# One block for the queries and the feed-forward stage of a transformer layer: seven iterations in which both are issued

## The chip, the cores and the metric

One Trainium2 chip, all 8 of its cores. A core has five engines that run side by side, each taking its own instructions strictly in program order: TensorE (PE in the profile; the loading of its weights is PEld), VectorE (DVE), ScalarE (ACT), GpSimd (POOL) and SyncE (SP), which here only issues DMAs. They are tied together by semaphores: an instruction adds to one when it is done, another engine waits for a count. The metric is the device time of the slowest core in microseconds (us). Each core gets the whole input, turned so that its own two batches come first; it does the attention and feed-forward work for all 16 batches, because the batch statistics of the last part need them all, and the experts for its own two.

## The reference, cut to what matters

The input x is 16 batches of 256 tokens of 128 numbers. In order:

```
h   = layernorm(x) * (1 + ca) + sa                    # modulation rows from c and wmod
# attention with random features, 16 heads of 64:
qf  = exp(dash - diag - max over the features) + eps   # dash = h Wq proj, diag = |h Wq|^2 / 2
kf  = exp(dash - diag - max over all tokens) + eps
attn = (qf @ (kf^T v)) / (qf @ sum(kf)) @ Wo
out1 = layernorm(h + attn) * ln1_g + ln1_b
y    = layernorm(out1 + elu(out1 @ W1 + b1) @ W2 + b2) * ln2_g + ln2_b
x    = x + ga * y
h2   = layernorm(x) * (1 + cb) + sb
# experts: product keys with a batch norm of the queries, top 8 of 32 x 32, gelu, weighted sum of up rows
out  = x + gb * experts(h2)
```

## The kernel before

The program is a row of blocks. In each block every engine has its own instruction list, and a block ends when all engines have come to its end. The blocks: setup, `keys_phase` (sums over keys and values of all batches), `queries_phase` (attention output for 32 tiles of 128 tokens), `ffn_phase` (feed-forward part for 16 batches of two tiles), `fold_phase` (batch norm folded into the keys) and `experts_phase`. On-chip memory is handed out per phase: the ffn tiles are allocated only when the large attention tiles (`G`, the query weights, `hT`) are gone. No planner orders anything: each engine's list is a loop, `sweep(engine, n, lag, body)`, whose body calls the steps of a software pipeline, each for an older tile.

**Queries (L750 to L1088), n is a tile.** In iteration it, PE projects tile it in two halves (`project`, L1033 and L1035, recorded as L89 to L91), transposes the normalised features of tile it-3 (L1070) and multiplies them with the key-value matrix of its batch (L1085). DVE takes the maxima (L835), sums the offset (L847) and subtracts it (L851) for tile it; normalises tile it-2 (L858, L860, L863), which needs POOL's weighted sums (L925, L929) of that tile; and adds the attention output of tile it-4 to `h` (L870), with its statistics (L876, L881). ACT squares, takes exponentials (L975) and copies out of PSUM (L980, L1003). So the last projection stands in iteration 31, and iterations 32 to 35 hold only what is left of tiles 28 to 31. For each batch the sum is then turned into a normalised x1: POOL's deviations (L944, L946), DVE's `mean_offset` (L906) and ACT's L1019; that is done so for the first 14 batches (`EARLY`, L55), while for the last two DVE does it at the start of the next block (L1192).

**Feed-forward (L1091 to L1502), b is a batch.** Iteration it: PE transposes x1 of batch it (L1412), does the first product of batch it-1 (12 matmuls, L1384, recorded as L89 to L91), the second product of batch it-2 (L1396, L1400). ACT makes `o1` out of the transposed x1 (L1346, L1355), keeps `z` (L1329) and takes its exponential (L1336); POOL splits `o1` in high and low parts (L1287), adds the shift (L1295) and makes inverse deviations (L1277, L1279); DVE makes `hid` (L1200) of batch it-2, statistics, gating and modulation of batch it-3 (L1176, L1186, L1210, L1215) and it-4 (L1225, L1229). 28 weight blocks are transposed by PE in 7 groups of four (L1454) and copied by DVE (L1251), three groups in iteration 2, three in 3, one in 4 (`W_FIRST`, `W_EACH`, L1152). Before the loop PE sums `w2` (L1469) and DVE makes constants (L1255 to L1263). SP issues the loads of this stage at its beginning (L1484 to L1500): keys, `down`, `w_q`, `up`, gamma, beta, and a row set per batch. Covariance (L1424) and the expert activations (L1465, L1370) follow in iterations 17 to 20.

## Time and profile before

| | us |
|---|---|
| median of 3 runs (lowest, highest) | 700.56 (699.29, 702.19) |
| the profiled execution, slowest core | 698.39 |
| its span, first to last instruction, core 0 | 696.6 |
| spans of the 8 cores | 691.9 to 696.6 |
| busy: PE 591.3, DVE 553.4, POOL 467.6, ACT 374.5 | 85%, 79%, 67%, 54% |

Busy times are of core 0, the slowest. PE's ends are modelled, so that a busy PE is no PE at its peak. "Granted clock" is the share of TensorE's full 2.4 GHz that it was given: 0.50 is 1.2 GHz. Times in the rows below count from the first instruction.

### The profile page before, as it was taken

Reading aid. Unit: us, or ns where it says so; the run is one execution under the profiler, and the core shown is the slowest. Engines: PE = TensorE matmul, PEld = TensorE weight load, DVE = VectorE, ACT = ScalarE, POOL = GpSimd, SP = SyncE. Lnnn points to the kernel's source line nnn. Section 1 sums busy time; section 2 is a strip of 40 time slices with the busy share of each in tenths; the row PEclk is TensorE's granted clock in tenths of the full one; section 3 lists DMA queues with packets and bytes.
Section 4 is the critical chain, followed back from the end, with each engine's and each line's share of the span. In section 5 each row is a group of like instructions: output and inputs, shape, how many; then the busy total and the mean of one; then the engine's idle time right before and its main releaser. Section 6 shows DMA issues by size and latency. Waiting matters only on the chain. (4 is left out here: it accounts for less than half of the span.)

```text
span 696.6 us, 11937 instructions; the slowest of 8 cores (691.9 to 696.6 us)
## 1 busy us (share of the span) xinstructions
PE 591.3 (85%) x3672; PEld 465.8 (67%) x3672; DVE 553.4 (79%) x1547; ACT 374.5 (54%) x717; POOL 467.6 (67%) x554
## 2 busy tenths in 40 slices
PE   4789999999997799999999999758788877736566
PEld 4666666666664588888878888657777876224566
DVE  2467888888885899999999999826988967689964
ACT  2455667666663666576757676546766721212321
POOL 2357777776862688888888888814677735168780
PEclk9679999999999999999999999969999998555556
DMA  6400000000000201120001100042111100000000
GB/s 187 122 22 9 16 16 9 16 8 16 8 1 16 80 31 32 32 60 33 32 32 58 35 31 32 1 104 94 48 46 47 45 2 1 1 1 0 5 4 8
DMA packets 18431, 23.36 MB, mean 34 GB/s; under 512 B 2560, under 2 KB 13488, under 8 KB 18240
## 3 DMA queue, kind: packets, MB, share of 16 engines
q1 hardware_dynamic: 18368, 22.60, 11.4%
q8 instruction: 30, 0.49, 0.3%
q14 instruction: 33, 0.27, 0.1%
HBM read 22.21 MB, written 0.38 MB: 32 GB/s over the span
## 5 line engine op out<-in xcount | busy, mean ns | idle before, releaser
L925 POOL TENSOR_TENSOR qry_weigh<-qry_qf,qry_ksb 128x512 f32<-128x512 f32 x64 | 96.8, 1513 | 0.2 <-ACT qry_qf L975 0.2
L975 ACT ACTIVATE qry_qf<-qry_qf 128x512 f32<-128x512 f32 x64 | 40.4, 631 | 70.7 <-DVE qry_qf L851 69.9
L1085 PEld LDWEIGHTS qry_pO<-w_G,qry_qnT 128*128 128x128 f32 x512 | 60.9, 191 | 10.3 <-ACT qry_qnT L1003 8.8
L1085 PE MATMUL qry_pO<-w_G,qry_qnT 128*128 128x128 f32 x512 | 63.9, 278 | 3.3 <-ACT qry_qnT L1003 3.3
L573 POOL TENSOR_TENSOR key_half<-key_sq 128x256 f32<-128x256 f32 x64 | 46.9, 732 | 26.8 <-ACT key_sq L700 26.3
L929 POOL TENSOR_TENSOR qry_wsum<-qry_weigh 128x256 f32<-128x256 f32 x64 | 60.7, 948 | 5.0
L636 PE MATMUL key_pG<-key_arg,w_h 128*128 128x512 f32 x128 | 60.2, 593 | 2.3 <-ACT key_arg L706 2.3
L451 DVE TENSOR_REDUCE key_rmax<-key_pD 128x1 f32<-128x512 f32 x64 | 43.9, 686 | 18.5 <-PE key_pD L91 18.5
L863 DVE SCALAR_TENSOR_TENSOR qry_qn<-qry_qf,qry_den 128x1024 f32<-128x1024 f32 x32 | 49.7, 1552 | 1.1
L1400 PE MATMUL ffn_pX<-w_w,ffn_hid 128*128 128x128 f32 x256 | 36.8, 289 | 16.1 <-DVE ffn_hid L1200 16.1
L700 ACT ACTIVATE key_sq<-key_pK 128x512 f32<-128x512 f32 x64 | 37.9, 592 | 19.2 <-PE key_pK L91 17.5
L917 POOL TENSOR_TENSOR qry_shift<-qry_sq 128x256 f32<-128x256 f32 x32 | 23.6, 736 | 34.6 <-ACT qry_sq L965 28.2
L468 DVE TENSOR_TENSOR key_arg<-key_pD,key_diag 128x512 f32<-128x512 f32 x64 | 44.3, 692 | 2.2
L851 DVE TENSOR_TENSOR qry_qf<-qry_pD,qry_off 128x512 f32<-128x512 f32 x64 | 44.3, 692 | 2.2
L1400 PEld LDWEIGHTS ffn_pX<-w_w,ffn_hid 128*128 128x128 f32 x256 | 32.6, 199 | 18.9 <-DVE ffn_hid L1200 18.9
L835 DVE TENSOR_REDUCE qry_shift<-qry_pD 128x8 f32<-128x512 f32 x64 | 43.2, 674 | 1.1 <-PE qry_pD L91 1.1
L585 POOL TENSOR_TENSOR key_kfs<-key_arg 128x512 f32<-128x512 f32 x32 | 40.4, 1285 | 5.2 <-ACT key_arg L706 5.2
L706 ACT ACTIVATE key_arg<-key_arg,key_ncmax 128x1024 f32<-128x1024 f32 x32 | 36.6, 1146 | 9.5 <-DVE key_ncmax L504 9.4
L717 ACT ACTIVATE w_G<-key_pG 128x512 f32<-128x512 f32 x32 | 19.2, 599 | 41.5 <-PE key_pG L636 41.5
L1329 ACT ACTIVATE ffn_z<-ffn_pF,ffn_b1p 128x256 f32<-128x256 f32 x64 | 25.3, 474 | 27.8 <-PE ffn_pF L91 27.8
L847 DVE TENSOR_REDUCE qry_off<-qry_shift 128x8 f32<-128x264 f32 x64 | 35.6, 556 | 4.4 <-POOL qry_shift L917 1.4
L458 DVE TENSOR_REDUCE key_diag<-key_half 128x8 f32<-128x256 f32 x64 | 26.5, 414 | 14.3 <-POOL key_half L573 14.2
(306 smaller groups left out, 1821.8 us busy)
## 6 DMA issues: line engine op xcount, KB each, us to landing
qry_ksb<-ks_rows SPq DMA_DIRECT2D x16, 512.0 KB, 3.7
ffn_rows<-mod_rows SPq DMA_DIRECT2D x16, 256.0 KB, 3.3
w_x<-in_L_attn_x SPq DMA_DIRECT2D x4, 512.0 KB, 8.2
key_rows<-mod_rows SPq DMA_DIRECT2D x16, 128.0 KB, 2.9
w_wq<-in_L_ffn_w_q SPq DMA_DIRECT2D x1, 1024.0 KB, 11.0
w_G<-in_L_attn_Wk SPq DMA_DIRECT2D x1, 512.0 KB, 3.1
w_G<-in_L_attn_Wq SPq DMA_DIRECT2D x1, 512.0 KB, 6.2
w_G<-in_L_attn_Wv SPq DMA_DIRECT2D x1, 512.0 KB, 7.6
```

What stands on the lines that cost most here:

```text
L451: nc.vector.tensor_reduce(rmax[:, q, 2 * j + u:2 * j + u + 1], pD[u][:], AX.X, MAX).then_inc(dash_max, 1)
L468: nc.vector.tensor_tensor(arg[:, q, j, u * 512:(u + 1) * 512].rearrange("p (h m) -> p h m", m=M), pD[u][:].rearrange("p (h m) -> p h m", m ...
L573: nc.gpsimd.tensor_tensor(half[:, u, :, :], heads[:, :, 0:DH // 2], heads[:, :, DH // 2:DH], ADD).then_inc(sq_halved, 1)
L585: nc.gpsimd.tensor_tensor(kfs[:, cols], arg[:, q, 0, cols], arg[:, q, 1, cols], ADD).then_inc(kfs_ready, 1)
L636: last = nc.tensor.matmul(pG[u][:], h[:, b, j, :], arg[:, q, j, u * 512:(u + 1) * 512], start=(j == 0), stop=(j == JT - 1))
L835: nc.vector.tensor_reduce(shift[u][:, :, (DH // 2, DH)[u]], pD[u][:].rearrange("p (h m) -> p h m", m=M), AX.X, MAX).then_inc(dash_max, 1)
L851: nc.vector.tensor_tensor(heads, pD[u][:].rearrange("p (h m) -> p h m", m=M), bc(off[:, u, :], 2, M), SUB).then_inc(arg_ready, 1)
L863: nc.vector.scalar_tensor_tensor(qn[:, n % 2, :].rearrange("p (h m) -> p h m", m=M), qf[:, n % 3, :].rearrange("p (h m) -> p h m", m=M), E ...
L925: nc.gpsimd.tensor_tensor(weigh[:, cols], qf[:, n % 3, cols], ksb[:, b % 2, cols], MUL).then_inc(weighed, 1)
L929: nc.gpsimd.tensor_tensor(wsum[:, heads, 0:M // 2], parts[:, :, 0:M // 2], parts[:, :, M // 2:M], ADD).then_inc(w_halved, 1)
L1085: last = nc.tensor.matmul(pO[:, 0, 0:D], qnT[:, p, :], kv[:, b, p, :], start=(p == 0), stop=(p == PAIRS - 1))
L1400: last = nc.tensor.matmul(pX[b % 2][:, j, :], hid[:, b % 2, f, tok], w["w2"][:, f, :], start=False, stop=(f == FC - 1))
```

## The change

The queries and the feed-forward stage become one block. `two_sweeps` runs, on each engine, the queries' body up to iteration 34 on PE, 36 on POOL, 37 on DVE and 38 on ACT (`TILES` + 3, 5, 6, 7) and, from iteration 32 on, the feed-forward body for it-32 right behind it. So each engine's list has the rest of the queries first and the feed-forward iteration behind it.

```diff
+def two_sweeps(first, count, start, second, lag):
+    for it in range(start + BATCH + lag):
+        if it < count:
+            first(it, it % 2, it // 2)
+        if it >= start:
+            second(it - start)
...
-            sweep(dve, TILES, 4, body)
+            two_sweeps(body, TILES + 6, TILES, ffn_vector(dve), FFN_LAG)
-            sweep(pool, TILES, 5, body)
+            two_sweeps(body, TILES + 5, TILES, ffn_gpsimd(pool), FFN_LAG)
-            sweep(act, TILES, 3, body)
+            two_sweeps(body, TILES + 7, TILES, ffn_scalar(act), FFN_LAG)
-            sweep(pe, TILES, 3, body)
+            two_sweeps(body, TILES + 3, TILES, ffn_tensor(pe), FFN_LAG)
```

To let both stages live together, PSUM banks are shared by name (`pF` on the two `pK` banks, `pA` on the first `pD`, `pX` on the second `pD` and the first `pE`, `pB` on the second `pE`, `pXf` on `pS`, `pC` on `pO`), and the ffn tiles get fixed homes inside attention tiles that are dead by then (`later_homes`): `z`, `ez`, `hid`, the rows, `o1b`, `down`, `krow`, `w_q` and others in the slots of `G` by batch, `wqT` in `Wvo`, `o1T` and `o1s` in `hT`, `up` in the query weights.

The constants and the sum of `w2` go to the start of the queries:

```diff
@@ queries, VectorE, between the copies L823 and the wait for tot_ready L825
+            nc.vector.memset(w["mone"][:], -1.0).then_inc(consts, 1)
+            nc.vector.tensor_scalar(w["b1p"][:], w["b1"][:], 1.0, None, ADD).then_inc(consts, 1)
+            nc.vector.tensor_tensor(rb[:, 0:1], w["ln1"][:, 1:2], w["b2"][:], ADD).then_inc(consts, 1)
@@ and behind L826
+            dve.wait_ge(consts, 3)
+            nc.vector.tensor_tensor(rb[:, 1:2], rb[:, 0:1], pO[:, 1, 0:1], SUB).then_inc(consts, 1)
@@ TensorE, sum_keys, ahead of L1052
+                for f in range(FC):
+                    nc.tensor.matmul(pO[:, 1, 0:1], w["w2"][:, f, :], w["ones"][:, 0:1], start=(f == 0), stop=(f == FC - 1))
```

All 16 batches are normalised by ACT (`EARLY` is gone, L1192 is gone), and PE's turn of x1 waits for each, and at first for the last subtraction of the queries:

```diff
-            for b in range(EARLY, BATCH):
-                normalise_x1(b)
...
-                if b >= EARLY:
-                    pe.wait_ge(x1_ready, (b - EARLY + 1) * JT)
+                if b == 0:
+                    pe.wait_ge(handed["dash_read"], 2 * TILES)
+                pe.wait_ge(handed["x1_ready"], (b + 1) * JT)
```

The seven groups of transposed weights move to earlier iterations and other banks, with waits of their own:

```diff
-        W_FIRST, W_EACH, W_BANKS = 2, 3, (pC, pXf)
+        W_AT = (0, 1, 1, 1, 2, 3, 3)
+        W_BANKS = (bank_x, pXf, bank_x, pXf, pXf, bank_y, pXf)
+        W_KEPT = (0, 0, 1, 2, 4, 0, 5)
...
+                    if k == 1:
+                        pe.wait_ge(handed["kv_kept"], 2 * BATCH)
+                    if W_KEPT[k]:
+                        pe.wait_ge(w_kept, W_KEPT[k])
```

SP, behind its last `ksb` load:

```diff
+            sp.wait_ge(handed["out_ready"], 13 * JT)
...            keys, down, w_q, then the rows of batches 0 to 3
+            sp.wait_ge(handed["q_ready"], 2 * TILES)
...            up, the rows of batches 4 to 15 (each waits for an older batch), gamma, beta
```

## Rows read from the trace of the kernel before

**Rows 1.** Stretches: us, each engine's busy time (instructions), granted clock, DMA share, GB/s

```profile
400.00:440.00 40.00, 39.38 (x298) 32.24 (x298) 38.71 (x73) 27.24 (x53) 34.23 (x36) 1.00 0.07 27
444.70:458.40 13.70, 8.13 (x66) 7.26 (x64) 7.76 (x22) 5.88 (x13) 7.96 (x11) 1.00 0.00 0
458.40:484.34 25.94, 19.20 (x123) 17.82 (x124) 10.52 (x30) 13.60 (x27) 7.36 (x11) 0.74 0.48 133
484.34:568.92 84.58, 68.19 (x545) 64.71 (x544) 76.61 (x260) 53.78 (x105) 59.03 (x94) 0.98 0.15 39
```

**Rows 2.** Timeline, end of the queries: start, duration, engine, line, [idle before <- releaser]

```profile
446.51 2.05 PE L1085 MATMUL qry_pO<-w_G,qry_qnT 128*128 128x128 f32 x16 [1.80 <-ACT qry_qnT L1003]
450.50 0.70 DVE L858 TENSOR_REDUCE qry_den<-qry_wsum 128x16 f32<-128x528 f32 x1 [1.61 <-POOL qry_wsum L929]
...
454.63 2.05 PE L1085 MATMUL qry_pO<-w_G,qry_qnT 128*128 128x128 f32 x16 [0.74 <-ACT qry_qnT L1003]
456.72 0.29 DVE L870 TENSOR_TENSOR w_h<-qry_pO,w_h 128x128 f32<-128x128 f32 x1 [2.76 <-PE qry_pO L1085]
```

**Rows 3.** Timeline, start of the feed-forward block, PE and DVE

```profile
459.02 1.84 PE L1469 MATMUL ffn_pXf<-w_ones,w_w 128*128 128x1 f32 x8 [2.33 <-PEq L753]
459.02 1.11 DVE L1192 TENSOR_SCALAR w_h<-w_h,w_mv,w_rs 128x128 f32<-128x128 f32 x4 [1.46 <-PEq L753]
...
460.72 0.67 PE L1412 MATMUL ffn_pA<-w_ident,w_h 128*128 128x128 f32 x2
...
463.30 0.58 PE L89 MATMUL ffn_pF<-ffn_o1s,w_w1s_high 128*128 128x256 f32 x1 [1.91 <-POOL ffn_o1s L1287]
...
466.02 0.63 PE L1412 MATMUL ffn_pA<-w_ident,w_h 128*128 128x128 f32 x2
...
469.08 1.22 DVE L1200 SCALAR_TENSOR_TENSOR ffn_hid<-ffn_ez,ffn_z 128x1024 f32<-128x1024 f32 x1 [8.01 <-ACT ffn_ez L1336]
```

**Rows 4.** Timeline, from the first weight copies to the fifth feed-forward iteration

```profile
475.05 0.69 DVE L1251 COPY w_keysT<-ffn_pC 128x512 f32<-128x512 f32 x1 [4.74 <-PE ffn_pC L1454]
...
476.27 0.36 PE L89 MATMUL ffn_pF<-ffn_o1s,w_w1s_high 128*128 128x256 f32 x1
...
477.16 0.48 DVE L1176 BATCH_NORM_STATS2 ffn_st<-ffn_pX 128x6 f32<-128x128 f32 x2
...
477.77 0.38 PE L1412 MATMUL ffn_pA<-w_ident,w_h 128*128 128x128 f32 x2
...
479.09 1.16 PE L1400 MATMUL ffn_pX<-w_w,ffn_hid 128*128 128x128 f32 x8 [0.72 <-DVE ffn_hid L1200]
479.66 1.17 ACT L1336 ACTIVATE ffn_ez<-ffn_z,ffn_mone 128x1024 f32<-128x1024 f32 x1
...
480.31 1.06 PE L1400 MATMUL ffn_pX<-w_w,ffn_hid 128*128 128x128 f32 x8
...
484.34 0.48 DVE L1176 BATCH_NORM_STATS2 ffn_st<-ffn_pX 128x6 f32<-128x128 f32 x2
```

**Rows 5.** Stretches of 2 us around the change of blocks, columns as in rows 1

```profile
456.00:458.00 2.00, 0.69 (x7) 0.49 (x5) 0.77 (x3) 0.00 (x0) 0.27 (x2) 1.00 0.00 0
458.00:460.00 2.00, 0.98 (x5) 1.01 (x5) 0.98 (x4) 0.00 (x0) 0.66 (x1) 0.67 0.00 0
```

**Rows 6.** Timeline, start of the queries

```profile
222.20 0.27 PE L1053 MATMUL qry_pO<-w_ident,w_ksum 128*128 128x128 f32 x1
...
224.37 0.42 DVE L826 TENSOR_SCALAR qry_kst<-qry_pS 128x256 f32<-128x256 f32 x1 [0.79 <-PE qry_pS L1055]
...
224.72 0.68 DVE L835 TENSOR_REDUCE qry_shift<-qry_pD 128x8 f32<-128x512 f32 x1
```

**Rows 7.** Last `ksb` issue on SP's timeline, and its first use on POOL's

```profile
422.73 0.32 SPq L804 DMA_DIRECT2D qry_ksb<-ks_rows  x1
...
440.22 2.26 POOL L925 TENSOR_TENSOR qry_weigh<-qry_qf,qry_ksb 128x512 f32<-128x512 f32 x1
```

**Rows 8.** DMA issues, 456 to 484 us: size, median us from issue to landing

```profile
w_down<-in_L_ffn_down_embed SPq DMA_DIRECT2D x1, 512.0 KB, 11.1
```

More of the change, by code:

```diff
@@ L774, in queries_phase @@
         qnT = t.sb("qnT", [P, PAIRS, P])
-        pK = [t.ps(f"pK{u}", [P, 512]) for u in range(2)]
+        pKK = t.ps("pK", [P, 2, 512])
+        pK = [pKK[:, u, :] for u in range(2)]
         pD = [t.ps(f"pD{u}", [P, 512]) for u in range(2)]
@@ L1243, in body @@
                 hidden(it - SECOND)
+                if it == MODULATED:
+                    for k in range(2):
+                        V.memset(h2[:, k, :, D:D + 1], 1.0)
                 modulate(it - MODULATED)
@@ L1466, in body, with sync @@
                     last.then_inc(g_ready, 1)
-            for f in range(FC):
-                last = nc.tensor.matmul(pXf[:, 0, 0:1], w["w2"][:, f, :], w["ones"][:, 0:1], start=(f == 0), stop=(f == FC - 1))
-            last.then_inc(w2_summed, 1)
-            sweep(pe, BATCH, COV, body)
-        @block.sync
-        def _(sp):
+            return body
+        def sync(sp):
             def load_rows(b):
@@ L1498, in _ @@
                 sp.dma_start(dst, src).then_inc(loaded, 16)
-            for b in range(2, BATCH):
-                load_rows(b)
-            for sem, count in ((loaded_first[0], 16), (loaded_first[1], 16), (loaded, 64)):
+            for sem, count in ((loaded_first[0], 16), (loaded_first[1], 16), (loaded_q, 16), (loaded, 48)):
                 sp.wait_ge(sem, count)
+        return vector, gpsimd, scalar, tensor, sync, COV
 def fold_phase(nc, w, io):
@@ L2056, in _, with later_homes, home @@
                     scatter(it - 1)
+def later_homes(nc, w):
+    BATCH_BYTES = HM * 4
+    def home(name, offset, shape, dt=F32):
+        return nc.alloc_sbuf_tensor_at("late_" + name, shape, dt, offset=offset)
+    g = w["G_at"]
+    for name, first in (("z", 0), ("ez", 2), ("hid", 4)):
+        w[name] = home(name, g + first * BATCH_BYTES, [P, 2, FC, SEQ])
+    w["ffn_rows"] = home("rows", g + 6 * BATCH_BYTES, [P, 4, len(ROWS), D])
+    w["o1b"] = home("o1b", g + 8 * BATCH_BYTES, [P, 4, SEQ])
+    w["down"] = home("down", g + 9 * BATCH_BYTES, [P, EB, P])
+    w["krow"] = home("krow", g + 10 * BATCH_BYTES, [P, 4, P])
+    w["keysT"] = home("keysT", g + 10 * BATCH_BYTES + 4 * P * 4, [P, PH, NK, 2])
+    w["wq"] = home("wq", g + 11 * BATCH_BYTES, [P, QB * P])
+    w["downT"] = home("downT", g + 13 * BATCH_BYTES, [P, EB, P])
+    turns, own = g + 14 * BATCH_BYTES, g + 15 * BATCH_BYTES
+    for k, name in enumerate(("yc", "xn_local", "hc")):
+        w[name] = home(name, turns + k * JT * D * 4, [P, JT, D])
+    w["iota8"] = home("iota8", turns + 3 * JT * D * 4, [P, EB, HALF], F16)
+    w["bkey"] = home("bkey", turns, [1, QB * NK])
+    w["h2"] = home("h2", own, [P, 2, JT, D + 1])
+    for k, name in enumerate(("grow", "brow")):
+        w[name] = home(name, own + 2176 + k * P * 4, [QB, P])
+    w["wqT"] = home("wqT", w["Wvo_at"], [P, QB, P])
+    w["onee"] = home("onee", g, [P, 2, P, HALF], F16)
+    for name, first in (("wsum", 8), ("prod", 9), ("wlow", 10)):
+        w[name] = home(name, g + first * BATCH_BYTES, [P, EB, P])
+    at = w["hT_at"]
+    w["o1s"] = [home(f"o1s{k}", at + k * 2 * SEQ * 4, [P, 2, SEQ], F32R) for k in range(2)]
+    w["o1T"] = home("o1T", at + 4 * SEQ * 4, [P, SEQ])
+    w["act_e"] = home("act_e", at, [P, LOCAL_TILES, EB, P])
+    w["iotaE"] = home("iotaE", at + BATCH * SEQ * 4, [P, P, HALF], F16)
+    at = w["WqP_at"]
+    w["upg"] = home("upg", at, [P, LOCAL, EB, D])
+    w["up"] = home("up", at + 2 * HM * 4, [P, EB, D])
+    w["h2T"] = home("h2T", at + 3 * HM * 4, [P, LOCAL, SEQ])
+    w["wkey"] = home("wkey", at + 3 * HM * 4 + LOCAL * SEQ * 4, [P, QB * NK])
 def build(nc, io, out):
@@ L2070, in build @@
         w["w1s"] = [t.sb("w1s" + part, [P, DFF], F32R) for part in ("_high", "_low")]
+        for name, shape in (
+            ("ksum", [P, BATCH, PAIRS]), ("hsum", [P, BATCH]), ("cmax", [P, BATCH]),
+            ("Wvo", [P, HEADS * D]), ("G", [P, BATCH, HM]),
+        ):
+            w[name + "_at"] = nc.sbuf_base
+            w[name] = t.sb(name, shape)
+        for name, shape in (("hT", [P, BATCH, SEQ]), ("WqP", [P, HM]), ("Wq", [P, HM])):
+            w[name + "_at"] = nc.sbuf_base
+            w[name] = [t.sb(name + part, shape, F32R) for part in ("_high", "_low")]
@@ new lines, in build @@
+            w["setup_sems"] = []
+            w["key_sems"] = []
+            setup(nc, w, io)
+            mod_rows = nc.dram_tensor("mod_rows", (BATCH, len(ROWS_KEYS + ROWS) * D), F32, kind="Internal").ap()
+            keys_phase(nc, w, mod_rows)
+        later_homes(nc, w)
+        for name, shape, dt in (
+            ("order", [P, PH, CAND], F32), ("cov", [P, D + 1], F32), ("b1p", [P, FC], F32), ("mone", [P, 1], F32), ("rb", [P, 2], F32),
+        ):
+            w[name] = t.sb(name, shape, dt)
@@ L2110 @@
+        queries_phase(nc, w, io, nc.dram_tensor("ks_rows", (BATCH * PAIRS, P), F32, kind="Internal").ap(), mod_rows)
+        fold_phase(nc, w, io)
+        experts_phase(nc, w, out)
 _NAMES = {
```

194 lines of the change are left out of this document (72 added, 122 removed).

## The prediction

> **What bounds the kernel now.** I read the busy time by stretch first, then the timeline around the change of blocks. In the queries' steady part DVE is busy 38.71 of 40 us, and from 484.34 to 568.92 it is busy 76.61 of 84.58 [rows 1]: both stages are bound by DVE. Between them it is not. From 444.7, when the last subtraction of the queries is nearly done, to 458.4 DVE works 7.76 of 13.7 us, and from 458.4 to 484.34 only 10.52 of 25.94 [rows 1]. The reader is to see two pipelines end to end: the first drains through round trips (ACT's copy, PE's product, DVE's addition: the waits of 1.80, 1.61, 0.74 and 2.76 us in [rows 2]), then comes a change of blocks (2.33 us without work on PE), then the second fills (DVE waits 8.01 us for the first exponential [rows 3] and 4.74 for the first weight group [rows 4]). In these 39.6 us DVE idles 21.4. That is what there is to gain; the waits of one drain and one fill are latencies, so they can lie side by side.
>
> **The change, part by part.** I follow the new order by hand with durations of the trace. Iteration 32 on PE ends with L1085 of tile 29: its start at 446.51, and 1.9 us until the next instruction can issue, gives 448.4.
>
> (1) The fill starts earlier. Before, x1 of batch 0 is turned at 460.72 [rows 3]. Now the turn stands right behind that L1085, at 448.4. Its new waits are over: by the timeline the last subtraction was done at 444.7 and x1 of batches 0 to 12 by 447.7. That is 12.3 us earlier. In it are the change of blocks, PE's sum (1.84) and DVE's 1.11 us of L1192, which leave this place [rows 3].
>
> (2) The fill runs through mixed iterations. On PE (warm): turn 448.4, first weight group, transposes of tile 30 to 450.2; L1085 of tile 30 has to wait for ACT, which now has three copies of `o1` (1.5 us) ahead of its 1.1 us for tile 30, so it runs 451.6 to 453.4 instead of from 450.2. Then the first product of batch 0. Before, first product to next turn took 463.30 to 466.02, 2.7 us; at full clock it takes 476.27 to 477.77, 1.5 [rows 3, 4]. So 453.4 to 454.9. The exponential ends 4.56 us after that product's start (476.27 to 479.66 + 1.17 [rows 4]): 458.0. Behind the turn of batch 1 come three weight groups. Three copies took 475.05 to 477.16, 2.1 us [rows 4]: with PE at 455.3 they end on DVE at 458.0. DVE has stood at the first of them since 453.4, in its queue behind it the addition of tile 30. Then: additions and statistics to 458.8, `hid` of batch 0 (1.22 [rows 3]) to 460.0.
> PE meanwhile: transposes of tile 31 at 457.2 (before: 452.8), ACT's copy, L1085 of tile 31 459.5 to 461.4 (before from 454.63: the drain ends some 5 us later, and that costs nothing by itself, because nobody but DVE's addition of tile 31 in iteration 35 waits for it). First product of batch 1 to 462.9, turn, second product of batch 0 463.3 to 465.6 (479.09 to 480.31 + 1.06 is 2.3 [rows 4]), one weight group, 466.0; DVE copies it to 466.9.
> Iteration 35 on DVE: addition, statistics and offset of the last tile, 1.0 us, to 467.9. Then feed-forward iteration 3. Before it took 477.16 to 484.34, 7.18 us with three copies of 0.7 [rows 4]; without them 5.1, to 473.0; its two copies end at 474.3. PE's second product of batch 1 ends at 472.1, its transposes 0.8 later, hidden within this.
> So feed-forward iteration 4 starts on DVE at 474.3 instead of 484.34: 10.0 us earlier. That is 12.3 at the start, minus 4.7 that queries' work pushes into the fill, plus 2.4 from two first products at full clock.
>
> (3) From there the stage is DVE's, as before [rows 1]. Iteration 4 loses its one copy (0.69 [rows 4]), 0.6 net of a memset; the offset of batches 14 and 15 adds 0.2. ACT gets four tiles of x1 (L1192 took 1.11 for four on DVE [rows 3]); ACT is busy 53.78 of 84.58 [rows 1], so they are hidden. If this cover were gone, 1.1 is what it costs. Net +0.4.
>
> (4) Start of the queries. The sum of `w2` now stands ahead of L1053. That instruction follows the first projection without a gap at 222.20, and DVE's loop, which is the bound from 224.72 on, hangs on it by way of L826 [rows 6]. Eight matmuls took 1.84 us at clock 0.50 to 0.67 [rows 3, 5]; here the clock is 1.00, so I take 0.9. DVE's three constants fit into the 0.79 us that it waits ahead of L826; the fourth instruction follows it, 0.15. Ends: 0 (all hidden) and 2.3 (no gain by the clock, constants not hidden). I take 1.0.
>
> (5) Loads. Keys, `down`, `w_q` and the rows are issued from about 423.1, behind the last `ksb` (422.73), whose first reader starts at 440.22 [rows 7]. The longest landing in the crowd of loads was 11.1 us [rows 8], 434 here: hidden with 6 us to spare. First weight use is at 448.8. Gamma and beta now queue behind the rows of batch 15, which wait for batch 11 at about 535; with 6 us of issue and 10 to land, 551, against an end of the stage near 567. Cost nothing; if late, what exceeds 16 us. The waits `kv_kept`, `w_kept`, and the new homes of tiles: 0, both ends within 0.3, since the instructions that they wait for are done in (2) before PE comes there, except the chain of the three groups, which is counted.
>
> Sum: 10.0 + 0.4 - 1.0 = 9.4 us. Against the profiled execution 698.39 that is 689.0. The median of the runs, 700.56, lies 2.2 higher; the same step gives 691.1.
>
> Bounds of (2), the one large unknown: if the queries' rest took nothing out of the fill, 12.3 + 2.4 = 14.7; if it stood wholly in series with it, from 448.4 to 457.5, 12.3 - 9.1 = 3.2. I take 10.0, from the order by instruction. After that the rest (3, 4) shifts these to 15 and 1.3.
>
> **The clock.** In the profile PE's clock was 1.00 at 456 to 458 and 0.67 in the next 2 us, after PE had stood still for 2.33 us [rows 3, 5], and at 0.50 the first product took 2.7 us. In my new order no such wait of PE remains (the longest are 1.4 and 1.9 us), and in the drain of before, with waits up to 1.80 us [rows 2], the clock stayed at 1.00 [rows 1]. So I take 2.4 GHz all through. The Trainium skill (TensorE: Matmul & The Clock Gate, A second HAM failure mode: psum-queue depth-cycling) speaks against that: small pauses of PE between groups of matmuls can be enough to make the clock swing down again. By that rule the mixed stretch, which is made of short groups and pauses, would run at 1.2 GHz; what that would cost is the first rival.
>
> **The rivals.**
> A. The clock falls in iterations 32 to 36. Each first product takes 2.7 instead of 1.5 us [rows 3, 4], three of them 3.6, and the second products and transposes some 1.5 more: 5 us of the 9.4 are lost, 4.4 remain, 696.1. For it: short bursts; the fall shown in rows 5. Against it: 444.7 to 458.4 at 1.00 with PE busy 8.13 of 13.7. Chance 0.12.
> B. The in-order queues give more away than I count: PE stands at the three groups for DVE, DVE at PE, and the rest of the queries lies mostly in series with the fill. Half-way between my value and the serial end, (10.0 + 3.2)/2 = 6.6, less 0.6: 6.0 gained, 694.5. For it: DVE's order puts copies ahead of the additions. Chance 0.12.
> C. It doesn't do what it says: the fill is limited by something that starts no earlier (a load, the turn's wait), and only the change of blocks goes, 1.5 to 2.3 us, against 1.0 in (4): 699.5. For it little: waits and loads are over by 448. Chance 0.07.
> D. Slower: every mixed iteration becomes a full round trip on the in-order queues: transposes, copy, product, addition (4.2 us: on the timeline the transposes of tile 31 start at 452.80, and L870 ends at 456.72 + 0.29 [rows 2]), then first product to exponential 4.56, `hid` 1.22, second product 2.3, group and copy 1.1: 13.5 us. I have four iterations from 444.7 to 474.3, 7.4 each. At 13.5 for three of them, 18 us are lost: 9.4 - 18, 709. It decides from (484.34 - 444.7)/4 = 9.9 us per iteration. Against it: `hid` in an iteration uses an exponential of the iteration before on ACT, the second product a first one of the iteration before, so a round does not close. Chance 0.05.
>
> **How the numbers follow.** Forecast 691.1 with 0.64, its own range 688 to 694. A, B, C, D: 0.12, 0.12, 0.07, 0.05. The bounds of (2) and (4) give 686 to 699. From 687 to 697 holds the forecast, B and most of A, and leaves out C, D and the far ends: about 2 in 10. Half a percent, 3.5 us, is what a measurement can tell from no change. Faster by more: 0.64 + B + three quarters of A, 0.85. Within: C and the rest of A, 0.10. Slower: D, 0.05.
>
> **What would show it right or wrong.** Right: the first turn of x1 near 449.4 (with the 1.0 of (4)), the first `hid` near 460, DVE's fifth feed-forward iteration near 475, L870 of the last tile late, near 467, clock 1.00 through 444 to 480, and the first subtraction of the queries about 1.0 later than now. Wrong: a clock of 0.50 there (A); waits of DVE on L1251 over 4 us each (B, D); a first turn near 457 (C); `ksb`'s reader after 441, or a wait for gamma at the end. A difference in the stretch after feed-forward iteration 5 would be something that I have not seen.

## The result and the profile after

| | before | after |
|---|---|---|
| median (lowest, highest), us | 701.38 (699.29, 702.26), 4 runs | 691.51 (690.36, 692.66), 4 runs |
| ratio, 95% interval | | 0.9864 [0.9834, 0.9893] |
| the profiled execution, its slowest core | 698.39 | 691.53 |
| its longest span | 696.6 (core 0) | 689.7 (core 1) |
| spans of the 8 cores | 691.9 to 696.6 | 685.5 to 689.7 |

The change makes the kernel 9.9 us faster by the medians. I had forecast 691.1. The sum came out, but partly because errors of both signs cancel. The experiments also say that the gain has another make-up than I gave it.

Line numbers of after: L1106 is the product that was L1085, L1415 the turn of x1, L96 to L98 the first product, L1402 the second, L1458 the weight groups and L1264 their copies, L1209 `hid`, L1191 the statistics, L889 the addition, L870 the subtraction, L882 the normalised queries, L944 POOL's weighing. Busy time of the whole, core 1:

```profile
PE 584.7 (85%) x3672; PEld 460.6 (67%) x3672; DVE 552.0 (80%) x1545; ACT 376.2 (55%) x721; POOL 467.4 (68%) x554
```

No engine's work changed by more than 1.2% (PE from 591.3 to 584.7; its matmuls count as shorter where the clock is full). The stretches of this core, cut at the same events as [rows 1] (40 us of steady queries; end of the last subtraction; fifth feed-forward iteration; the 84.58 us behind it). Columns: length, busy us (instructions) of PE, PEld, DVE, ACT, POOL, granted clock, DMA share, GB/s.

```profile
404.00:444.00 40.00, 38.92 (x296) 31.61 (x295) 38.28 (x71) 27.38 (x53) 32.99 (x34) 1.00 0.37 100
447.68:458.40 10.72, 7.80 (x52) 7.56 (x53) 6.79 (x16) 5.41 (x12) 7.03 (x8) 0.84 0.01 2
458.40:477.77 19.37, 16.14 (x138) 15.48 (x137) 10.36 (x28) 14.84 (x32) 7.30 (x11) 1.00 0.00 1
477.77:562.35 84.58, 67.03 (x549) 63.77 (x549) 75.94 (x264) 55.19 (x108) 60.91 (x99) 1.00 0.14 39
```

From the last subtraction (447.68) to the fifth iteration (477.77) it is now 30.1 us, of which DVE idles 12.9; before it was 39.6 with 21.4 idle [rows 1]. DVE's work hardly changed (18.3 before, 17.2 now): what went is idle time. The second of these rows holds the miss as well, the clock of 0.84.

The order of the mixed stretch on PE, core 1 (start, duration, engine, line, operation, [idle before <- releaser]):

```profile
449.47 3.38 PE L1106 MATMUL qry_pO<-w_G,qry_qnT 128*128 128x128 f32 x16 [1.80 <-ACT qry_qnT L1022]
452.64 0.63 PE L1415 MATMUL qry_pD<-w_ident,w_h 128*128 128x128 f32 x2
...
455.82 2.05 PE L1106 MATMUL qry_pO<-w_G,qry_qnT 128*128 128x128 f32 x16 [1.13 <-ACT qry_qnT L1022]
457.63 0.36 PE L96 MATMUL qry_pK<-late_o1s,w_w1s_high 128*128 128x256 f32 x1
...
463.69 2.05 PE L1106 MATMUL qry_pO<-w_G,qry_qnT 128*128 128x128 f32 x16 [1.36 <-ACT qry_qnT L1022]
...
467.44 1.06 PE L1402 MATMUL qry_pD<-w_w,late_hid 128*128 128x128 f32 x8
```

And on DVE:

```profile
453.86 0.69 DVE L1264 COPY late_keysT<-qry_pD 128x512 f32<-128x512 f32 x1 [2.63 <-PE qry_pD L1458]
...
459.99 0.69 DVE L1264 COPY late_downT<-qry_pS 128x512 f32<-128x512 f32 x1 [2.62 <-PE qry_pS L1458]
...
462.84 1.19 DVE L1209 SCALAR_TENSOR_TENSOR late_hid<-late_ez,late_z 128x1024 f32<-128x1024 f32 x1
470.09 0.69 DVE L1264 COPY late_wqT<-qry_pS 128x512 f32<-128x512 f32 x1 [6.05 <-PE qry_pS L1458]
470.70 0.28 DVE L889 TENSOR_TENSOR w_h<-qry_pO,w_h 128x128 f32<-128x128 f32 x1
...
477.77 0.48 DVE L1191 BATCH_NORM_STATS2 ffn_st<-qry_pE 128x6 f32<-128x128 f32 x2
```

The reader is to see the same L1106 twice at 2.05 us and once at 3.38; the first product close behind the second L1106, where before it came 8.7 us behind the last product of the queries [rows 2, 3]; and DVE's waits, which are the waits for weight groups. The addition of the last tile comes 23.0 us behind the last subtraction (470.70 - 447.68) instead of 12.0 [rows 2], and in nobody's way.

One core is not enough to judge parts of 1 us, because cores start their queries up to 7 us apart and some lose clock at other places. So from here on I give means over the 8 cores of each profiled execution, cut at events on DVE (and the first turn of x1 on PE). All in us; "start" is from the maximum of the keys, the block's first DVE instruction, to the first maximum of the queries.

| profile | start | first maximum to last subtraction | to first turn of x1 | to first `hid` | to iteration 3 (its statistics) | to iteration 4 | sum of the last four | iteration 4 to last `hid` |
|---|---|---|---|---|---|---|---|---|
| before | 3.98 | 220.01 | 15.87 | 8.33 | 7.31 | 7.18 | 38.69 | 75.32 |
| after | 4.88 | 221.23 | 4.56 | 10.16 | 8.64 | 6.28 | 29.64 | 74.54 |
| e1 | 4.93 | 221.32 | 4.23 | 10.19 | 8.64 | 6.28 | 29.34 | 74.56 |
| e2 no overlap | 4.96 | 221.32 | 11.91 | 11.45 | 4.72 | 6.28 | 34.36 | 74.48 |
| e3 constants late | 3.98 | 220.03 | 4.05 | 10.20 | 8.64 | 6.28 | 29.17 | 74.73 |
| e4 ffn first | 4.96 | 221.36 | 0.05 | 12.20 | 6.52 | 8.62 | 27.39 | 75.60 |
| e5 before, 4 spare | 4.36 | 221.25 | 15.42 | 8.18 | 8.13 | 7.18 | 38.91 | 75.32 |
| e6 loads late | 5.01 | 221.37 | 4.20 | 10.50 | 8.49 | 6.28 | 29.47 | 74.57 |
| e7 start later by 2 | 4.93 | 221.27 | 12.01 | 6.92 | 5.08 | 6.50 | 30.51 | 74.49 |
| e8 e3 and e4 | 3.98 | 220.01 | 0.06 | 12.50 | 6.52 | 8.62 | 27.70 | 75.78 |
| e9 before, 1 spare | 4.36 | 219.95 | 15.66 | 8.30 | 7.92 | 7.18 | 39.06 | 75.31 |
| e10 e3, pause filled | 3.98 | 219.99 | 4.05 | 10.19 | 8.64 | 6.28 | 29.16 | 74.70 |
| e11 e3 again | 3.97 | 220.00 | 4.41 | 10.18 | 8.64 | 6.28 | 29.51 | 74.74 |
| e12 no overlap, old groups | 4.98 | 221.35 | 12.11 | 10.79 | 8.40 | 7.19 | 38.48 | 75.43 |

The mean span falls by 694.58 - 687.52 = 7.1 us. It is made of 9.05 in the fill (38.69 - 29.64) and 0.78 behind it, less 0.90 at the start, 1.22 in the steady part of the queries, which no step of mine had, 0.7 in the blocks ahead of the queries, which the change doesn't touch and which differ by as much from run to run, and nothing net behind the last `hid`. The medians fall by 9.9 (7.5 to 11.6 by the interval), in e1 by 8.3 (0.9892 [0.9868, 0.9916]). The 7.1 lies just under the first interval and inside the second; one profiled execution of each kernel can't tell it from either. A few of the times below were taken in a slower state that any kernel can fall into: medians are over all of a kernel's times, ratios and their intervals over the others alone.

### The profile page after: what moved, and what is told of

The parts are those of the page before. It is cut to its first block and busy times, and to the rows that moved or that the text cites. A ratio compares the mean times of both kernels' runs of the same rounds, so it can differ in the third digit from the quotient of the medians.

```text
span 689.7 us, 11941 instructions; the slowest of 8 cores (685.5 to 689.7 us)
## 1 busy us (share of the span) xinstructions
PE 584.7 (85%) x3672; PEld 460.6 (67%) x3672; DVE 552.0 (80%) x1545; ACT 376.2 (55%) x721; POOL 467.4 (68%) x554
## 5 line engine op out<-in xcount | busy, mean ns | idle before, releaser
L944 POOL TENSOR_TENSOR qry_weigh<-qry_qf,qry_ksb 128x512 f32<-128x512 f32 x64 | 95.8, 1496 | 0.2 <-ACT qry_qf L994 0.2
L1106 PEld LDWEIGHTS qry_pO<-w_G,qry_qnT 128*128 128x128 f32 x512 | 62.1, 195 | 11.4 <-ACT qry_qnT L1022 9.8
L1106 PE MATMUL qry_pO<-w_G,qry_qnT 128*128 128x128 f32 x512 | 65.2, 281 | 4.3 <-ACT qry_qnT L1022 4.3
L882 DVE SCALAR_TENSOR_TENSOR qry_qn<-qry_qf,qry_den 128x1024 f32<-128x1024 f32 x32 | 50.7, 1585 | 1.3 <-DVE qry_den L879 0.2
L707 ACT ACTIVATE key_sq<-key_pK 128x512 f32<-128x512 f32 x64 | 37.9, 593 | 20.8 <-PE key_pK L98 17.4
L936 POOL TENSOR_TENSOR qry_shift<-qry_sq 128x256 f32<-128x256 f32 x32 | 23.6, 736 | 36.9 <-ACT qry_sq L984 29.6
L870 DVE TENSOR_TENSOR qry_qf<-qry_pD,qry_off 128x512 f32<-128x512 f32 x64 | 44.2, 691 | 2.2
L713 ACT ACTIVATE key_arg<-key_arg,key_ncmax 128x1024 f32<-128x1024 f32 x32 | 36.6, 1147 | 9.4 <-DVE key_ncmax L511 9.2
L866 DVE TENSOR_REDUCE qry_off<-qry_shift 128x8 f32<-128x264 f32 x64 | 35.5, 555 | 4.4 <-POOL qry_shift L936 1.4
L1330 ACT ACTIVATE late_z<-qry_pK,w_b1p 128x256 f32<-128x256 f32 x64 | 25.1, 477 | 24.2 <-PE qry_pK L98 24.2
L1065 PE MATMUL qry_pS<-w_Wvo,w_G 128*64 128x128 f32 x512 | 35.5, 282 | 2.8 <-ACT w_G L999 2.0
L96 PE MATMUL key_pK<-w_Wk_high,w_hT_high 128*128 128x512 f32 x64 | 34.5, 539 | 2.0 <-POOL w_hT_low L596 2.0
## 6 DMA issues: line engine op xcount, KB each, us to landing
late_wq<-in_L_ffn_w_q SPq DMA_DIRECT2D x1, 1024.0 KB, 13.2
```

Source lines behind the costliest of these rows:

```text
L870: nc.vector.tensor_tensor(heads, pD[u][:].rearrange("p (h m) -> p h m", m=M), bc(off[:, u, :], 2, M), SUB).then_inc(arg_ready, 1)
L882: nc.vector.scalar_tensor_tensor(qn[:, n % 2, :].rearrange("p (h m) -> p h m", m=M), qf[:, n % 3, :].rearrange("p (h m) -> p h m", m=M), E ...
L944: nc.gpsimd.tensor_tensor(weigh[:, cols], qf[:, n % 3, cols], ksb[:, b % 2, cols], MUL).then_inc(weighed, 1)
L1106: last = nc.tensor.matmul(pO[:, 0, 0:D], qnT[:, p, :], kv[:, b, p, :], start=(p == 0), stop=(p == PAIRS - 1))
```

## The experiments

**The change again (e1).** No edit.

> The changed kernel again, beside the three others on one chip. The profile of the changed kernel gives 691.5 us; both theories expect 691 to 692, and in the trace the same two odd spots: DVE's loop loses 1.2 us near tile 22 of the queries on all cores, and PE's clock falls to 0.50 ahead of the first L1106 of the mixed stretch on some of the cores (5 of 8 so far).

Measured: 692.57 us beside 700.92 of before, a little above what I expected. Both odd spots came again, the fallen clock on 3 of 8 cores this time. The row in the table repeats the one of after within 0.3 us, so differences of over half a microsecond between rows of the table can be read, except where the clock is in play.

**How much of the gain is overlap (e2, e12).** e2 keeps all of the new code but starts the feed-forward iterations when the queries' are done:

```diff
-            two_sweeps(body, TILES + 6, TILES, ffn_vector(dve), FFN_LAG)
+            two_sweeps(body, TILES + 6, TILES + 7, ffn_vector(dve), FFN_LAG)
...          (POOL, ACT, PE likewise: TILES + 7)
```

> The fused block, but the feed-forward body starts 7 iterations later, so that each engine issues all of the queries' rest before the first feed-forward iteration. Homes, banks, early loads, moved constants and the spread weight groups stay. Theory (drain and fill lie side by side): the stretch from the last subtraction of the queries to the fifth feed-forward iteration on DVE is 38.7 us before (mean of 8 cores) and 29.6 with the change; here the fill starts at sub+15, 1.7 us earlier than before, and two copies fewer stand in its iterations 2 and 3, 2.1 us: 34.9, so 5.3 us more than the changed kernel, 696.8 us. Rival (the change of blocks and the spread weight groups bring it, the overlap nothing): 30 to 31 us, 692 us.

Measured: 698.74 us, ratio 0.9975 [0.996, 0.999]; 34.36 us from the last subtraction to iteration 4. The theory's number for the fill holds, the rival's does not; the time is 1.9 us longer than expected. The parts of that number do not hold: the turn came 11.9 us behind the last subtraction and not 15, and the first `hid` 11.5 behind the turn, 8.3 before. The overlap itself is thus 34.36 - 29.64 = 4.7 us (5.0 against e1), and the other 38.69 - 34.36 = 4.3 us come without any overlap. I had put 1.7 of those down to the change of blocks and 2.1 to the copies. e12 tests that: e2 with the weight groups back in the iterations and the banks that they had before, with the waits that go with them, the rest as in e2:

```diff
-        W_AT = (0, 1, 1, 1, 2, 3, 3)
+        W_AT = (2, 2, 2, 3, 3, 3, 4)
-        W_BANKS = (bank_x, pXf, bank_x, pXf, pXf, bank_y, pXf)
-        W_KEPT = (0, 0, 1, 2, 4, 0, 5)
+        W_BANKS = (pC, pXf, pC, pXf, pC, pXf, pC)
+        W_KEPT = (0, 0, 1, 2, 3, 4, 5)
```

> The version without overlap (e2), with the seven groups of transposed weights back in feed-forward iterations 2, 2, 2, 3, 3, 3 and 4, as they were before. Theory: most of the 4.3 us that e2 gains over the kernel before without any overlap comes from the groups, which no longer stand together in front of the fourth iteration: last subtraction to the fifth iteration 36 to 37 us, time 700. Rival (it comes from the change of blocks that is gone): 34.4 to 34.9, time 698.7.

Measured: 702.51 us, 1.0036 [1.0021, 1.0052], and 38.48 us to iteration 4. The groups are the larger part, as the theory had it, and larger than it said. With the change of blocks gone and the groups in their old place nearly nothing is gained (38.69 - 38.48 = 0.2), and the kernel is slower than before, since it pays for the constants. So by the means over the cores the 9.05 us of the fill are 0.2 from the block change, 4.1 from the groups (38.48 - 34.36) and 4.7 from the overlap. DVE's timeline on core 0 shows what the groups do. In e12:

```profile
468.05 1.23 DVE L1206 SCALAR_TENSOR_TENSOR late_hid<-late_ez,late_z 128x1024 f32<-128x1024 f32 x1 [8.46 <-ACT late_ez L1334]
474.06 0.69 DVE L1261 COPY late_keysT<-qry_pO 128x512 f32<-128x512 f32 x1 [4.78 <-PE qry_pO L1455]
474.66 0.68 DVE L1261 COPY late_downT<-qry_pS 128x512 f32<-128x512 f32 x1
475.56 0.69 DVE L1261 COPY late_downT<-qry_pO 128x512 f32<-128x512 f32 x1 [0.21 <-PE qry_pO L1455]
476.17 0.48 DVE L1188 BATCH_NORM_STATS2 ffn_st<-qry_pD 128x6 f32<-128x128 f32 x2
```

In e2:

```profile
466.64 0.69 DVE L1264 COPY late_downT<-qry_pS 128x512 f32<-128x512 f32 x1 [5.70 <-PE qry_pS L1458]
467.25 0.68 DVE L1264 COPY late_downT<-qry_pD 128x512 f32<-128x512 f32 x1
468.15 0.69 DVE L1264 COPY late_wqT<-qry_pS 128x512 f32<-128x512 f32 x1 [0.21 <-PE qry_pS L1458]
468.79 1.23 DVE L1209 SCALAR_TENSOR_TENSOR late_hid<-late_ez,late_z 128x1024 f32<-128x1024 f32 x1
473.21 0.69 DVE L1264 COPY late_wqT<-qry_pS 128x512 f32<-128x512 f32 x1 [3.19 <-PE qry_pS L1458]
473.82 0.48 DVE L1191 BATCH_NORM_STATS2 ffn_st<-qry_pD 128x6 f32<-128x128 f32 x2
```

In e12 the groups come behind PE's second product of batch 0, and three copies stand between it and its statistics, as in [rows 4]: `hid` to statistics takes 8.1 us. In e2 the copies lie in DVE's wait ahead of the first `hid`, one is left behind it, and it takes 5.0.

That stretch holds clock as well. Here it is on core 0 and core 5 of before, core 0 of e12 and core 0 of e2, in this order (columns as above, the clock third from the end):

```profile
469.08:477.16 8.08, 7.64 (x53) 7.43 (x54) 3.12 (x5) 4.50 (x9) 1.42 (x2) 0.80 0.72 246
469.72:476.23 6.51, 6.07 (x53) 5.86 (x53) 3.12 (x5) 4.40 (x9) 1.42 (x2) 1.00 0.69 236
468.05:476.17 8.12, 7.68 (x53) 7.47 (x53) 3.12 (x5) 4.50 (x9) 1.42 (x2) 0.79 0.00 0
468.79:473.82 5.03, 5.03 (x45) 5.01 (x45) 1.84 (x4) 4.40 (x9) 1.43 (x2) 1.00 0.00 0
```

The same work with the same three copies takes 8.1 us where the clock falls and 6.5 where it does not. It fell there on four cores of before, on all eight of e12 and on none of e2. So the 0.2 is a net figure: up to the first `hid` e12 is 1.3 us ahead of before (22.90 us behind the last subtraction against 24.20), and it gives 1.1 back here (8.40 against 7.31). Nor is the turn's whole lead kept: it comes 3.8 us earlier (12.11 against 15.87), but then PE waits 4.62 us for `o1` instead of 1.91, because ACT now has the normalisation of the last batches in front of it. An estimate with 6.5 us for this stretch on every core of before and e12 makes 37.9 and 36.6 of their 38.69 and 38.48: 1.3 for the change of blocks, 2.2 for the groups, 4.7 for the overlap, and 0.8 that is clock. Whether the fall comes from the edit of e12 is not shown; with the kernel before it is on eight cores in e5 and on seven in e9.

**The loads (e6).** All loads of the feed-forward stage wait for the last subtraction instead of being issued from 13 batches on:

```diff
-            sp.wait_ge(handed["out_ready"], 13 * JT)
+            sp.wait_ge(handed["dash_read"], 2 * TILES)
```

> The changed kernel, but SP issues the loads of keys, down, w_q and the first rows only after the last subtraction of the queries, 20 us later than in the changed kernel, about 14 us earlier than before the change. Theory (the first weight group is needed 5.0 us after the last subtraction, and everything of PE's mixed iterations is queued behind it): keys land 8 us after the issue, so PE stands about 3.5 us, and last subtraction to fifth feed-forward iteration takes 33 instead of 29.5 us, 695 us in all. Rival (loads are hidden anyway): 29.5, 691.5.

Measured: 29.47 us in the fill, one time of 693.68. The rival's number: issuing the loads early brings nothing on most cores. On one core the first `hid` came 1.7 us later than in after (11.94 instead of 10.2 from the turn), and that was the slowest core.

**A shorter overlap (e7).** The feed-forward iterations start two later (`TILES + 2`): five mixed iterations instead of seven.

> The changed kernel with the feed-forward body beginning two iterations later, so that only iterations 34 to 38 are mixed. Theory (what lies side by side is what is gained): the first turn comes right behind L1106 of the last tile, 11.9 us after the last subtraction, and from there to the fifth feed-forward iteration it takes 20.4 us (25.1 with the change, less the 4.7 us that the queries push into it): 32.3 us, between 29.5 (all seven mixed) and 34.4 (none). About 694.5 us. Rival (the rest of the queries costs the fill as much as it hides, so that fewer mixed iterations do as well): 29.5 to 30.

Measured: 30.51 us, one time of 694.46. Nearer to the rival. The first turn comes as late as in e2 (12.01 and 11.91), so that what e7 has over e2, 3.9 us (34.36 - 30.51), all lies behind it. The first product, in e2 and in e7, core 0 of both:

```profile
463.01 0.58 PE L96 MATMUL qry_pK<-late_o1s,w_w1s_high 128*128 128x256 f32 x1 [4.18 <-POOL late_o1s L1289]
```

```profile
460.86 0.39 PE L96 MATMUL qry_pK<-late_o1s,w_w1s_high 128*128 128x256 f32 x1 [1.48 <-POOL late_o1s L1289]
```

In e2 ACT finishes all of the queries, up to the normalisation of the last batch, before it makes the first `o1`; PE waits 4.18 us, and on all eight cores the clock is at 0.50 behind that wait, where the product takes 2.7 us. In e7 PE waits 1.48 us, and on all eight cores the clock stays at 1.00 and the product takes 1.5. So of the 4.7 us of overlap five mixed iterations give 3.9 and the two more of the change 0.9 (30.51 - 29.64), and part of it is clock. How much is open.

**The other order within an iteration (e4).** Each engine issues the feed-forward iteration first and the rest of the queries behind it:

```diff
     for it in range(start + BATCH + lag):
+        if it >= start:
+            second(it - start)
         if it < count:
             first(it, it % 2, it // 2)
-        if it >= start:
-            second(it - start)
```

> In every iteration from 32 on each engine issues the feed-forward iteration first and the rest of the queries behind it. Theory (the fill is the longer chain, and what of the queries stands ahead of it delays it): the first turn of x1 comes 1.5 instead of 4.6 us after the last subtraction and the first product of batch 0 no longer stands behind L1106 of tile 30; against that DVE waits 1.2 us at the first weight copy with the last normalisations behind it, and POOL's split stands ahead of its last products. In all -2: 689.5 us. Rival (in the in-order queues the rest of the queries, now behind, holds the fill of the next iterations): +3, 694.5 us.

Measured: 27.39 us in the fill, 2.2 less than after, as expected, with the first turn at once behind the last subtraction (0.05 us) and no fallen clock on any core; but 1.1 us more from iteration 4 to the last `hid` (75.60). The time is 691.99 beside 692.57 of e1, 0.9879 [0.9856, 0.9903] against 0.9892 [0.9868, 0.9916]: not to be told apart, and 2.5 above the time that I expected.

**The constants and the sum of `w2` (e3, e11, e5, e9).** e3 makes them where they are first needed: the three constants and their sum in feed-forward iteration 0 on DVE, the eight matmuls of the sum in iteration 32 on PE, in a pause that PE has there.

```diff
@@ TensorE, queries' body
+                if it == TILES:
+                    pe.wait_ge(q_squared, 2 * TILES)
+                    for f in range(FC):
+                        last = nc.tensor.matmul(pK[1][:, 0:1], w["w2"][:, f, :], w["ones"][:, 0:1], ...)
+                    last.then_inc(w2_summed, 1)
@@ VectorE, feed-forward body, it == 0: mone, b1p, rb, and behind w2_summed the difference
@@ start of the queries: the same instructions taken out on both engines
```

> The sum of w2 and the four constants go back out of the start of the queries: PE sums w2 in iteration 32, ahead of L1106 of tile 29, where it waits some 2 us for ACT, and DVE makes the constants at the head of its first feed-forward iteration. Theory: (a) DVE's first maximum comes 0.9 us earlier after the start of the queries (4.9 back to 4.0 us); (b) the 1.2 us lost near tile 22 came from DVE being 0.15 to 0.2 us later than POOL at their shared memory access there, and that lateness from DVE's instruction stream being four instructions longer, so it goes too (221.2 back to 220.0 us from first maximum to last subtraction); (c) PE's clock stays at 1.00 in iteration 32 on all cores, since it no longer stands still there, 0.9 us on average. In all -3.0: 688.5 us. Rival (the loss near tile 22 has to do with the new homes or semaphores): only (a) and (c), 689.7 us, and the 1.2 us stay. If (c) fails too: 690.6.

Measured: 689.28 us, 0.9836 [0.981, 0.9862], 3.3 less than e1 beside it. (a) and (b) hold to 0.1 us; (c) does not: on 2 of 8 cores the product in iteration 32 still took 3.51 and 3.62 us. Measured once more:

> The version with the constants late once more, timed beside e10: 689.3 us, 11 to 12 us less than the kernel before; last subtraction to the fifth feed-forward iteration 29.2 as a mean over cores, a fallen clock in iteration 32 on some cores.

Measured: 689.16 us, 0.9839 [0.9821, 0.9856]. The clock had fallen on 4 cores.

So the constants cost 0.9 at the start, as I had it, and 1.2 more somewhere in the next 220 us. To see whether a few instructions of DVE alone do that, e5 takes the kernel before and puts four spare ones at that place (three ahead of L825's wait, one behind L826; results unused), with PE as it was:

```diff
+            nc.vector.memset(spare[:, 0:1], -1.0)
+            nc.vector.tensor_scalar(spare[:, 1:5], w["b1"][:], 1.0, None, ADD)
+            nc.vector.tensor_tensor(spare[:, 5:6], w["ln1"][:, 1:2], w["b2"][:], ADD)
             dve.wait_ge(tot_ready, 1)
...
+            nc.vector.tensor_tensor(spare[:, 6:7], w["ln1"][:, 1:2], w["b2"][:], SUB)
```

> The kernel before, with four small VectorE instructions more at the start of the queries, of the kinds and at the places of the changed kernel, into a spare tile that nobody reads (no sum of w2 on PE, no semaphore, no new homes). Theory (the longer instruction stream makes DVE late by 0.15 to 0.2 us near tile 22, POOL gets the memory first there): first maximum to last subtraction takes 221.2 us instead of 220.0, with DVE's L863-type instruction of 2.3 us at the same tile. Rival (the new homes, semaphores or the sum of w2 do it): 220.0.

Measured: 221.25. Four small instructions outside the loop cost 0.38 us where they stand and 1.24 us in the loop. The single time, 701.22, is not finer than that. Counted from the first maximum, DVE's additions (L870 in before) come at the same time as before to 0.1 us until tile 21, then 0.6 to 0.7 later at tile 22 and 1.1 to 1.2 later from tile 23 on, in after (core 1) and in e5 (core 0) alike. The two engines at that place. In before, core 0:

```profile
397.90 1.26 DVE L863 SCALAR_TENSOR_TENSOR qry_qn<-qry_qf,qry_den 128x1024 f32<-128x1024 f32 x1
```

```profile
398.03 2.25 POOL L925 TENSOR_TENSOR qry_weigh<-qry_qf,qry_ksb 128x512 f32<-128x512 f32 x1
```

In after, core 1:

```profile
399.79 2.32 DVE L882 SCALAR_TENSOR_TENSOR qry_qn<-qry_qf,qry_den 128x1024 f32<-128x1024 f32 x1 [0.20 <-DVE qry_den L879]
```

```profile
399.76 1.27 POOL L944 TENSOR_TENSOR qry_weigh<-qry_qf,qry_ksb 128x512 f32<-128x512 f32 x1
```

In e5, core 0:

```profile
398.00 2.32 DVE L868 SCALAR_TENSOR_TENSOR qry_qn<-qry_qf,qry_den 128x1024 f32<-128x1024 f32 x1 [0.20 <-DVE qry_den L865]
```

```profile
397.96 1.27 POOL L930 TENSOR_TENSOR qry_weigh<-qry_qf,qry_ksb 128x512 f32<-128x512 f32 x1
```

Whichever of the two comes first here runs in 1.26 or 1.27, and the other takes 2.25 to 2.32. In the loop of before DVE is first at every second tile, 15 times and mostly by 0.13 us, so POOL pays, and POOL has time. At the tiles between POOL is first by about 0.46 us in all these kernels, and DVE's instruction takes 1.90 us there. In after and e5 DVE stands still at this one meeting for 0.20 us between two of its own instructions (0.03 to 0.04 elsewhere); it comes 0.03 to 0.04 us behind POOL, and pays 1.06 us of its own path. The Trainium skill (GPSIMD Engine Reference, Key points) says that GpSimd shares its SBUF interfaces with VectorE, with contention for instructions of VectorE with two SBUF inputs. L863 has two, and the trace agrees with 2.25 against 1.27 us.

I took the flip for a matter of the late start. e9 puts in only the one spare instruction behind L826:

> The kernel before with one spare VectorE instruction of about 0.15 us (a 128x1 subtraction into a scratch tile) behind L826, where four of them cost 0.38 at the start and 1.24 us near tile 22. Theory (VectorE and GpSimd meet at one instruction, and whoever is first makes the other wait its whole length): from the first maximum to the end of the last subtraction it is 220.0 or 221.2, nothing between; since the margin at that meeting is about 0.13 us, I expect 221.2. Rival (the cost grows with the work added): about 220.3.

Measured: 219.95, and 0.38 at the start. Nothing between the two values, but on the other side from my number: the start was as late as in e5, and the meeting did not flip. So lateness at the start is not the cause. What differs is the place of DVE's 0.20 us stop: in before, e3 and e9 there is none at that tile. Why it stands there in after and e5, which both have four more instructions of DVE in front, stays open.

**Both edits together (e8).** e3 with the order of e4 (the sum of `w2` moved to the first feed-forward iteration of PE).

> Feed-forward iteration first and constants late together; PE's sum of w2 stands at the head of its first feed-forward iteration, where it waits 2 us for the last subtraction anyway, DVE's constants ahead of its first weight copy. Theory (the two effects are at different places and add): start of the queries 4.0, first maximum to last subtraction 220.0, last subtraction to fifth feed-forward iteration 27.4; 2.2 us less than the feed-forward-first kernel and 1 less than the constants-late kernel: 688.3 us, 0.982 of before. Rival (they use the same slack, or the order gives its gain back later): 689.3, as with the constants late alone.

Measured: 690.85 us, 0.986 [0.9831, 0.9889], 2.6 above the theory's. Start, steady part and fill are as the theory has them (3.98, 220.01, 27.70), but 75.78 follows instead of 74.73: of the 1.5 us that the order gains over e3 in the fill, 1.05 is given back. The mean spans are 685.09 (e8) and 684.10 (e3). The other order brings nothing.

**PE's clock in iteration 32 (e10).** e3 with the sum of `w2` done twice, so that PE's pause there is filled:

```diff
-                    for f in range(FC):
+                    for f in list(range(FC)) + list(range(FC)):
```

> The version with the constants late (e3), and in iteration 32 the sum of w2 on TensorE done twice over, so that TensorE's wait for ScalarE's copy of tile 29 is filled with 16 small matmuls instead of 8. Theory (the clock falls because TensorE stands still there): the first product L1105 of that iteration takes 2.05 us on all eight cores, last subtraction to first turn 3.7 to 3.9 on all, mean of last subtraction to the fifth feed-forward iteration 28.9 to 29.2, time as e3 or up to 0.5 us less. Rival (the fall has nothing to do with that wait): still some cores with 3.3 to 3.7 us for that product.

Measured: 689.25 us, 0.9836 [0.9819, 0.9853], the same as e11 beside it. On 2 of 8 cores the product still took 3.44 and 3.66 us. The stretches of one of them (core 2), columns as above:

```profile
447.00:448.00 1.00, 1.00 (x10) 0.99 (x10) 0.93 (x3) 1.00 (x3) 1.00 (x1) 1.00 0.00 0
448.00:449.00 1.00, 1.00 (x6) 1.00 (x6) 1.00 (x1) 1.00 (x3) 0.92 (x2) 0.53 0.00 0
```

By the profile PE was busy throughout, and its clock fell all the same. The pause right in front is therefore not needed for the fall. With it the falls were on 5 of 8 cores in after and 3 of 8 in e1, with part of it on 2 and 4 (e3, e11), without it on 2 (e10); eight cores a run are too few to say more.

## Why the prediction was right, and where it was not

**(1) The fill starts earlier: right, less 0.9.** I had the first turn 3.7 us behind the last subtraction (448.4 - 444.7). On the three cores of after with full clock it is 3.68; on the other five 5.0 to 5.2; the mean is 4.56.

**The clock: right for the fill, missed in iteration 32.** I took 2.4 GHz all through. The stretches of after around iteration 32, core 1:

```profile
448.00:450.00 2.00, 0.53 (x4) 0.53 (x5) 1.88 (x5) 2.00 (x6) 1.75 (x3) 0.99 0.00 0
450.00:452.00 2.00, 2.00 (x11) 2.00 (x10) 1.19 (x3) 0.67 (x2) 2.00 (x2) 0.50 0.00 0
...
460.00:468.00 8.00, 6.20 (x53) 5.76 (x52) 3.75 (x7) 5.91 (x14) 1.66 (x3) 1.00 0.00 0
```

The product of tile 29 ran at 1.2 GHz on five cores, which is 1.3 to 1.6 us each. It was there to be seen: in before the same L1085 took 3.5 to 3.6 us on 3 of the 8 cores, where later waits hid most of it (their first turn of x1 came 16.2 to 16.5 us behind the last subtraction, that of the others 15.2 to 16.0). I had read core 0 alone, where it took 2.05 [rows 2]. Behind that product the clock is 1.00 through the short groups and pauses of the mixed stretch. The rule of the Trainium skill that I had weighed (TensorE: Matmul & The Clock Gate, A second HAM failure mode: psum-queue depth-cycling) would have it swing there; in this stretch it did not, with PE busy 6.20 of 8 us. Rival A, in its full size, did not come. That the fill runs at full clock is a part of the gain: from the last subtraction to iteration 4 the clock was at 0.50 for 10.2 us in before, 6.4 in e2, 2.1 in after and 0.9 in e7 (means over the cores). I had this as 2.4 us for two first products. By the means it is 1.7: 2.73 and 1.94 us in before, on core 0 alone 2.73 twice, and 1.5 each in after.

**(2) The mixed iterations: the sum was right, its parts were not.** Behind the last subtraction I had `hid` of batch 0 at 14.1, iteration 3 at 23.2 and iteration 4 at 29.6 us; the means are 14.7, 23.4 and 29.6. The turn came 0.9 later than I said, and what lay behind it was 0.8 shorter (25.1 instead of 25.9). DVE's second and third wait for groups were 2.62 and 6.05 us where my order by hand gives about 2.5 and 6.2, so following the queues instruction by instruction was good to about a microsecond at each step. But I put the gain down to a turn that is 12.3 us earlier (11.3 by the means), and priced the change of blocks alone at 1.5 to 2.3 (rival C). That term is 0.2 by e12, or 1.3 by the estimate without the clock. The weight groups, which I counted as 2.1 us of DVE copies that leave iteration 3, are 4.1, or 2.2 by that estimate. The order that I followed contained them, and so the sum held them without my naming them as a cause. The serial end of my bounds, 3.2 us gained (35.5 us against the mean of the cores), stood 1.1 above e2's 34.36.

**(3) Behind the fill: +0.8 for +0.4.** 75.32 became 74.54. The signs of the parts were right. Moving the groups gave 0.95 behind iteration 4 (75.43 in e12, 74.48 in e2) where I had 0.6; the rest cost 0.11 (75.43 - 75.32) where I had 0.2.

**(4) The start: right, with something missing behind it.** 0.90 for 1.0. Start of the queries in after, core 1, against [rows 6], PE and DVE:

```profile
223.03 0.95 PE L1072 MATMUL qry_pO<-w_ones,w_w 128*128 128x1 f32 x8
223.85 0.31 PE L1074 MATMUL qry_pO<-w_ident,w_ksum 128*128 128x128 f32 x1
...
226.06 0.42 DVE L843 TENSOR_SCALAR qry_kst<-qry_pS 128x256 f32<-128x256 f32 x1 [0.41 <-PE qry_pS L1076]
226.40 0.15 DVE L847 TENSOR_TENSOR w_rb<-w_rb,qry_pO 128x1 f32<-128x1 f32 x1
226.47 0.69 DVE L854 TENSOR_REDUCE qry_shift<-qry_pD 128x8 f32<-128x512 f32 x1
```

The eight matmuls took 0.95 us (0.9 in the sum). The 1.22 us at tiles 22 and 23 had no step at all: I took the steady part as unchanged because its work is. That it hung on 0.13 us stood in the trace of before, in the pair of L863 and L925.

**(5) The loads: right.** The last `ksb` landed in 6.6 us, `w_q` in 13.2, 2.1 more than my longest, the rows in 11.0, all behind other work; by e6 even 20 us less of lead would have done on most cores.

**What cancelled.** My sum stood on core 0, where the drain and fill of before took 39.63 us, 0.94 more than the mean of the cores: it was one of the cores with the clock at 0.50 for longest. Against the means my steps give 8.5 us instead of 9.4. Measured in the profiles are 7.7 for the parts that the change touches (9.05 + 0.78 - 0.90 - 1.22), and by medians 9.9 and 8.3. Of the rivals, B, C and D would leave a fill of 33.0, 37.3 or more, and 47.6 us on core 0 (39.6 less 6.6 and 2.3, and 29.6 plus 18); in after it is 30.2 there and 28.8 to 30.2 on the others, which rules them out. (The terms of D's 13.5 add up to 13.4, which changes nothing.) It was luck that the fill came out even: the turn was 0.9 us late, mostly by the clock, and what lay behind it 0.8 shorter than I had it.
